# A two-layer decoder on one core: the first loads and the zeroing of row buffers change places in the DMA queue

## The diff under test

The weights are split: four stay in front (`mats`, `bcol`, `cst`, `brow`), and six, those of routing, of the shared expert and of the last selection, get a semaphore of their own, for which TensorE waits ahead of the routing matmul. The first group's inputs and context are issued between the two lots, and the zeroing behind both. The zeroing still has seven pieces, but each partition now writes one unbroken stretch of its buffer in each, where two of the seven wrote 192 of each row's 201 elements and one the other 9. The loop of SyncE over the groups is unrolled.

```diff
@@ pe_first
+            pe.wait_ge(sem("late_in"), 16 * N_WLATE)
             once(pe, sem("xT_ready"), 2 * g + 1, s)
@@ block.sync
             for dst, src in ((W[:], io["mats"]), (bcol[:], io["bcol"]), (cst[:], io["cst"]),
-                             (gate_w[:], io["gate_w"]), (ws1[:], io["ws1"]), (ws3[:], io["ws3"]), (ws2[:], io["ws2"]),
-                             (sel_w[:], io["sel_w"]),
                              (brow[:].rearrange("p n d -> p (n d)"),
-                              io["brow"].rearrange("n d -> (n d)").partition_broadcast(P)),
-                             (gate_b[:], io["gate_b"].partition_broadcast(P))):
+                              io["brow"].rearrange("n d -> (n d)").partition_broadcast(P))):
                 sp.dma_start(dst, src).then_inc(sem("w_in"), 16)
+            def inputs(g):
+                sp.dma_start(xTl, io["xT"][:, g * GW:(g + 1) * GW]).then_inc(sem("xT_in"), 16)
+                sp.dma_start(xl, x_in[:, g * GT:(g + 1) * GT, :]).then_inc(sem("x_in"), 16)
+            def context(g):
+                for j in range(2):
+                    sp.dma_start(ctx2[:, :, j, :], io["ctxT"][:, g * GW:(g + 1) * GW].rearrange("p (b k) -> p b k", b=GB))\
+                      .then_inc(sem("ctx_in"), 16)
+            inputs(0)
+            context(0)
+            for dst, src in ((gate_w[:], io["gate_w"]), (ws1[:], io["ws1"]), (ws3[:], io["ws3"]), (ws2[:], io["ws2"]),
+                             (sel_w[:], io["sel_w"]), (gate_b[:], io["gate_b"].partition_broadcast(P))):
+                sp.dma_start(dst, src).then_inc(sem("late_in"), 16)
             sp.wait_ge(sem("zero_ready"), 1)
-            for n, v in ((2, taken_rows[0:SLOTS, 0:3 * D // 2].rearrange("(c p n) w -> c p n w", c=2, p=P)),
-                         (GROUPS, made_rows.rearrange("(c p n) w -> c p n w", c=GROUPS, p=P))):
-                for c in range(n):
-                    w = v.shape[-1]
-                    sp.dma_start(v[c], yrows[:].rearrange("p n d -> p (n d)")[:, 0:v.shape[2] * w].rearrange("p (n w) -> p n w", w=w))\
-                      .then_inc(sem("zeroed"), 16)
-            sp.dma_start(taken_rows[:, 3 * D // 2:row].rearrange("(p n) w -> p n w", p=P),
-                         yrows[:].rearrange("p n d -> p (n d)")[:, 0:(SLOTS // P) * (row - 3 * D // 2)]
-                         .rearrange("p (n w) -> p n w", n=SLOTS // P)).then_inc(sem("zeroed"), 16)
-            with sp.Fori(0, GROUPS) as g:
+            zeros = yrows[:].rearrange("p n d -> p (n d)")
+            for buf in (taken_rows, made_rows):
+                flat = buf.rearrange("(p n) w -> p (n w)", p=P)
+                for at in range(0, flat.shape[1], GT * TOP0 * D):
+                    n = min(GT * TOP0 * D, flat.shape[1] - at)
+                    sp.dma_start(flat[:, at:at + n], zeros[:, 0:n]).then_inc(sem("zeroed"), 16)
+            for g in range(1, GROUPS):
                 sp.wait_ge(sem("in_used"), g * 2 + 2)
-                sp.dma_start(xTl, ...)
-                sp.dma_start(xl, ...)
+                inputs(g)
                 sp.wait_ge(R0("xr_done"), g * 2 + 2)
-                for j in range(2):
-                    sp.dma_start(ctx2[:, :, j, :], ...)
+                context(g)
@@ constants of the file
-N_WLOAD = 10
+N_WLOAD = 4
+N_WLATE = 6
```

More of the change, by code:

```diff
@@ L1135, in _ @@
             sp.sem_inc(sem("out_done"), 16)
-            n = 0
             for dst, src in ((W[:], io["mats"]), (bcol[:], io["bcol"]), (cst[:], io["cst"]),
-                             (gate_w[:], io["gate_w"]), (ws1[:], io["ws1"]), (ws3[:], io["ws3"]), (ws2[:], io["ws2"]),
-                             (sel_w[:], io["sel_w"]),
                              (brow[:].rearrange("p n d -> p (n d)"),
-                              io["brow"].rearrange("n d -> (n d)").partition_broadcast(P)),
-                             (gate_b[:], io["gate_b"].partition_broadcast(P))):
+                              io["brow"].rearrange("n d -> (n d)").partition_broadcast(P))):
@@ L1143, in _ @@
                 sp.dma_start(dst, src).then_inc(sem("w_in"), 16)
-                n += 1
-            assert n == N_WLOAD
-            sp.wait_ge(sem("zero_ready"), 1)
-            for n, v in ((2, taken_rows[0:SLOTS, 0:3 * D // 2].rearrange("(c p n) w -> c p n w", c=2, p=P)),
-                         (GROUPS, made_rows.rearrange("(c p n) w -> c p n w", c=GROUPS, p=P))):
-                for c in range(n):
-                    w = v.shape[-1]
-                    sp.dma_start(v[c], yrows[:].rearrange("p n d -> p (n d)")[:, 0:v.shape[2] * w].rearrange("p (n w) -> p n w", w=w))\
-                      .then_inc(sem("zeroed"), 16)
@@ L1159, in _ @@
+            sp.wait_ge(sem("zero_ready"), 1)
+            zeros = yrows[:].rearrange("p n d -> p (n d)")
[5 more added lines that the diff above has]
+            for g in range(1, GROUPS):
                 sp.wait_ge(sem("in_used"), g * 2 + 2)
-                sp.dma_start(xTl, io["xT"][:, bass.ds(g * GW, GW)]).then_inc(sem("xT_in"), 16)
@@ L1161, in _ @@
-                sp.dma_start(xl, x_in[:, bass.ds(g * GT, GT), :]).then_inc(sem("x_in"), 16)
+                inputs(g)
                 sp.wait_ge(R0("xr_done"), g * 2 + 2)
-                for j in range(2):
-                    sp.dma_start(ctx2[:, :, j, :], io["ctxT"][:, bass.ds(g * GW, GW)].rearrange("p (b k) -> p b k", b=GB))\
-                      .then_inc(sem("ctx_in"), 16)
+                context(g)
             sp.wait_ge(R0("xr_done"), 2 * GROUPS + 2)
@@ L1203, in _ @@
                 sp.wait_ge(R1("v_ready"), g * 8 + 4 * GROUPS)
-                for j in range(2):
-                    sp.dma_start(ctx2[:, :, j, :], io["ctxT"][:, g * GW:(g + 1) * GW].rearrange("p (b k) -> p b k", b=GB))\
-                      .then_inc(sem("ctx_in"), 16)
+                context(g)
                 if not g:
```

## What the kernel has to compute

```python
x = _layernorm(x + _L0_attn_ref(x, ...))               # self-attention, one head
x = _layernorm(x + _L0_xattn_ref(x, ctx, ctx, ...))    # attention to the context, 16 heads
x = _layernorm(x + _L0_ffn_ref(x, ...))                # 64 experts, 6 per token, at most 64 rows each, and a shared expert
x = _layernorm(x + _L1_attn_ref(x, ...))
x = _layernorm(x + _L1_xattn_ref(x, ctx, ctx, ...))
x = _layernorm(x + _L1_ffn_ref(x, ...))                # attention with relative positions, then 32 experts, 4 per token

# inside _L0_ffn_ref: rows of a slot that no token takes stay zero, and a token beyond the capacity adds nothing
xb = jnp.zeros((E, CAP, D)).at[se, pos].set(xf[tok], mode='drop')
y = jnp.zeros_like(xf).at[tok].add(contrib * wf[:, None])
```

## Baseline

| | before |
|---|---|
| time, median of 3 runs | 1132.3 us (1126.39 to 1133.49) |
| profiled execution: time, span | 1120.44 us, 1118.6 us |
| busy TensorE, VectorE, ScalarE, GpSimd | 799.2, 625.7, 373.2, 169.1 us |
| mean granted TensorE clock | 0.894 |
| chain that ended last: PE, DVE, DMA | 51%, 25%, 4% of the span |

### One profiled run, no edit

How to read it: one execution, slowest core, us unless ns; L and a number is a source line. 1 busy time by engine, 2 the same in 40 slices (tenths; PEclk the granted TensorE clock), 3 DMA queues, 4 the chain that set the end, 5 groups by cost and what they waited for, 6 DMA issues and landing times.

```text
span 1118.6 us, 16792 instructions
## 1 busy us (share of the span) xinstructions
PE 799.2 (71%) x5862; PEld 530.0 (47%) x5906; DVE 625.7 (56%) x1903; ACT 373.2 (33%) x722; POOL 169.1 (15%) x196
## 2 busy tenths in 40 slices
PE   0277787877747657676679687678697478697797
PEld 0145455454516524424456535455545355454575
DVE  1055645565502245455757577657568656658666
ACT  1043432425203314442235343126253125263232
POOL 0000624336173610000000000000000000000000
PEclk9999998999978979898889897689898589899699
DMA  9800101000038360071000072000054000033000
GB/s 257 211 20 1 50 1 38 1 20 1 2 102 235 102 226 1 1 259 42 0 1 2 0 229 82 2 1 1 1 184 119 9 1 1 1 112 114 10 1 10
DMA packets 50975, 68.50 MB, mean 61 GB/s; under 512 B 28444, under 2 KB 41370, under 8 KB 50011
## 3 DMA queue, kind: packets, MB, share of 16 engines
q1 hardware_dynamic: 43163, 65.79, 19.5%
q0 software_dynamic: 5632, 0.77, 0.5%
q10 hardware_dynamic: 2112, 1.05, 0.3%
HBM read 39.56 MB, written 39.26 MB: 70 GB/s over the span
## 4 chain that ended last, share of the span: by engine, by line
PE 51%; DVE 25%; issue 8%; ACT 5%; POOL 4%; DMA 4%; SPq 1%; DVEq 0%; POOLq 0%; ACTq 0%
PE PS L546 10%; PE PS L540 9%; PE PS L523 7%; DVE mx L927 4%; DVE work L928 4%; PE PS L422 3%; PE PS L407 3%; DVE acc L1060 3%; DVE work L925 3%; DMA land<-in_xT 3%; PE PS L387 2%; POOL rstd L1235 2%; PE PS L416 2%; PE PS L319 2%; ACT work L664 2%
## 5 line engine op out<-in xcount | busy, mean ns | idle before, releaser
L1060 DVE SCALAR_TENSOR_TENSOR acc<-PS,gate,acc 128x128 f32<-128x128 f32 x512 | 144.0, 344 | 131.8 <-PE PS L546 131.7
L546 PEld LDWEIGHTS PS<-late,land 128*128 128x128 f32 x1024 | 145.7, 209 | 106.1 <-issue 105.6
L546 PE MATMUL PS<-late,land 128*128 128x128 f32 x1024 | 149.4, 294 | 30.4 <-DVE acc L1060 30.3
L1235 POOL TENSOR_TENSOR rstd<-ve,half 128x2 f32<-128x2 f32 x64 | 43.9, 702 | 828.8 <-DVE ve L827 828.8
L523 PE MATMUL PS<-warm_b,ones_b 128*128 128x512 bf16 x476 | 148.1, 411 | 27.0 <-DMA yrows<-made_rows 17.4
L540 PE MATMUL PS<-xT,late 128*128 128x512 f32 x256 | 152.7, 683 | 18.8 <-ACT land L725 13.6
L725 ACT ACTIVATE land<-PS 128x512 f32<-128x512 f32 x128 | 77.0, 601 | 129.8 <-PE PS L540 129.4
L1242 POOL DMA_INDIRECT taken_rows<-tab,dest x96 | 93.9, 978 | 88.8 <-DVE dest L1000 61.1
L664 ACT ACTIVATE work<-work 128x1024 f32<-128x1024 f32 x48 | 51.1, 1064 | 140.6 <-DVE work L928 140.6
L416 PE MATMUL PS<-cst,work 128*128 128x128 f32 x384 | 55.4, 291 | 39.0 <-ACT work L664 39.0
L620 ACT ACTIVATE xT<-PS 128x256 f32<-128x256 f32 x48 | 18.5, 385 | 193.0 <-PE PS L319 193.0
(11 more groups left out here) (174 smaller groups left out, 1084.8 us busy)
## 6 DMA issues: line engine op xcount, KB each, us to landing
relbuf<-big SPq DMA_DIRECT2D x16, 1016.0 KB, 4.6
work<-in_w SPq DMA_DIRECT2D x24, 352.0 KB, 5.1
big<-relbuf SPq DMA_DIRECT2D x32, 256.0 KB, 4.2
made_rows<-yrows SPq DMA_DIRECT2D x4, 1536.0 KB, 18.4
yrows<-made_rows SPq DMA_DIRECT2D x8, 768.0 KB, 7.4
ctx<-in_ctxT SPq DMA_DIRECT2D x16, 256.0 KB, 7.5
late<-taken_rows SPq DMA_DIRECT2D x8, 402.0 KB, 6.8
taken_rows<-yrows SPq DMA_DIRECT2D x2, 1536.0 KB, 15.1
```

The costliest lines, as they stand in the source:

```text
L546: last = mm(PS[:, output[(e - 1) % n], t * D:(t + 1) * D], he[:, (e - 1) % 2, t * P:(t + 1) * P], values[:, e - 1, :], start=True, stop=True)
L1060: last = V.scalar_tensor_tensor(acc[:, t, :], PS[:, output[(e - 1) % n], t * D:(t + 1) * D], gate[:, t, e - 1:e], acc[:, t, :], ALU.mult, ...
```

## Timing with the edit

The edit saved 3.1% of the run time.

| | before | after |
|---|---|---|
| time, median of 4 runs each | 1130.24 us (1126.39 to 1133.49) | 1097.72 us (1085.91 to 1099.34) |
| ratio, 95% interval | | 0.9691 (0.9615 to 0.9767) |
| profiled execution: time, span | 1120.44, 1118.6 us | 1099.34, 1097.5 us |
| mean granted TensorE clock of it | 0.894 | 0.872 |

The medians differ by 32.5 us, the two profiled spans by only 21.1 us. The profiled execution of before was quicker than all the timed runs of its kernel, and that of after the slowest of its four, so the spans understate the change. Where time came and went is read from stretches, not from the two ends.

A forecast was written before the change was run, and what follows sets the result against it. The prediction took a DMA queue, with no engine working, to bound the kernel where the change acts. From 1132.3 us it took 37 us for the earlier start and added 1 us of contention: 1096 us, range 1088 to 1105.

The forecast's parts named there:

- The queue is the bound, and the order is the cure: Before the first projection: zeroing fills the DMA queue ahead of xT, idling TensorE until 49.59 us; reordering lands xT about 11.5 us.
- The start at 12 to 14 us, set by the weights, one matmul and the table of relative positions: First projection: weights land near 9.2 us, matmul and ScalarE work end near 12.3 us, so it starts at 12 to 14.
- The start moves the end one for one: First projection's earlier start: the 36 to 37 us removed all lie on the chain that sets the end.
- The unbroken pieces: Zeroing of the row buffers: 9360 KB take 23 us at 414 GB/s, and the slow tail at 30 GB/s goes.
- Nothing waits for the zeroing: First group: zeroing ends before 45 us; the scatter needs it only after the routing softmax, at about 67 us.
- What comes back: 1 us of contention, a group that "otherwise only shifts": Groups after the earlier start: 1 us allowed for contention; a group lasts 63.7 us and otherwise only shifts.

## Review

### Why the prediction was right, and where it missed

The main cause is the place of the first xT in the DMA queue. Before the change it stood behind the zeroing, and TensorE started its first projection at 49.59 us; ahead of the zeroing it starts at 12.31 us, and these 37.3 us lie on the chain that sets the end. The time fell from 1130.24 to 1097.72 us; 1096 us had been predicted. That the total came so close is in part luck: the sum began from 1132.3 us, 2.1 us more than the time before as measured in the end, and took off 36 us where the times differ by 32.5 us, and these two errors partly cancel.

- **The queue is the bound, and the order is the cure.** Right. With the order changed alone, and the zeroing in its old pieces, the kernel started 37.5 us earlier and took 1093.98 us against 1131.53 before it: the whole gain. The Trainium skill ("DMA: Bandwidth & Descriptors", section "Queues, rings and completion order") says that each DMA engine consumes the descriptors of a ring in order. The trace agrees: xT, issued behind the zeroing from 20.47 us on, let TensorE go only at 49.59 us.
- **The start at 12 to 14 us, set by the weights, one matmul and the table of relative positions.** Right: the weights were there at 8.97 us (9.2 predicted), the table was ready at 11.97 us (12.3 predicted), xT by about 10.2 us (11.5 predicted), and the projection was released by the table, not by xT.
- **The start moves the end one for one.** Right to within a few microseconds. With TensorE made to wait for the zeroing it started 26.6 us later than with the order alone changed, and took 27.4 us longer; beside the whole change with the zeroing issued late it started 26.7 us later and took 30.1 us longer. With the unbroken pieces alone it started 15.5 us earlier than before the change, and took 15.0 us less.
- **The unbroken pieces.** They were predicted to end the slow tail and to zero in 23 us; in the run that waited for them they took 25.2 us from the first issue (13.48 us) to landing. But once xT is ahead of them, their speed had no use here: the old pieces, ending past 50 us, delayed nothing that the time shows.
- **Nothing waits for the zeroing.** Right: the first scatter came at 79.21 us and had waited for its indices.
- **What comes back: 1 us of contention, a group that "otherwise only shifts".** This step missed, in kind and size. In the profiled executions the first group took 65.99 us instead of 63.21, the three behind it 3.1 us more. It was not contention: with the zeroing finished before TensorE began, the group still took 65.63 us, and with the zeroing held back to 30.53 us 65.78 us. It was TensorE's clock: 0.97 granted in place of 1.00, VectorE's busy time the same (35.73 and 35.70 us), TensorE's 2.8 us longer. Pairs of matmuls took 1.06 us until about 17.6 us, 5 us into the group, where they had been at 0.59 us from about 53 us on, 3.5 us into it; after a pause of 2.79 us at 25.7 us they took 1.06 us again, and before the change, after the same pause, 0.60 us. By the first matmul behind these slow pairs the group was 19.63 us in, where it had been 16.85 us in before: the whole 2.78 us. With the order alone changed, the pairs took 0.59 us after that pause although the zeroing ran beside them, and the clock fell after a later one, at 61.5 us, with 3 GB/s of traffic.

So of 37.3 us, 31.3 were left where the second loop begins. In that loop the profiled execution lost 10.2 us more, at a clock of 0.85 against 0.87. No run shows that this comes from the change: with the order alone changed the loop took 722.6 us, with the zeroing later 725.7, with the pieces alone and with TensorE held back 729.0 each, against 722.4 before it and 732.6 after. The profiled execution of before took 1120.44 us where its timed runs had 1126 to 1133; the medians, 32.5 us apart, lie near the 31.3 us. That they lie so near is partly luck as well: with the order alone changed the times differ by 37.6 us and the traces by 29.8 us at the start of the second loop, with the zeroing later by 40.3 and 32.0 us.

Left open: why the clock fell in some first groups and not in others. The start, early or late, does not settle it: groups that began at 12.0, 12.1, 12.3 and 38.7 us lost 2.3 to 2.8 us, those that began at 34.1 and 49.6 us did not, each seen in one profiled execution. The four that lost are the four with the new order, and their next three groups took 2.2 to 3.1 us more too; the two of the old order lost nothing in either. Whether the new order has a part in it or this is chance, six executions do not tell. Whether the whole change is slower or quicker than the order alone is also open; their ratios, 0.9691 and 0.9682, lie well inside each other's intervals.

### What to carry to other kernels

Look at what the first wait of the busiest engine waits for, and at all that stands ahead of that transfer in its queue: bulk work that is wanted late, such as clearing a buffer, goes behind what is wanted first. Making the bulk work faster was worth here what it shortened that wait, 15 us, and nothing that the runs could tell once it was out of the way. Work out what the moved transfer will be released by next (here a table, at 12.31 us), and do not put a few microseconds that come back down to contention before the clock's rows and the durations of single matmuls have been read.

### What the runs showed of the hardware

- An issue can block its queue's engine for long: behind the zeroing with its pieces of 192 and 9 elements a row, SyncE's issue of one 256 KB load lasted 21.43 us. Behind the unbroken pieces, with the same bytes ahead, it lasted 0.90 us, but the third and fourth load behind them then took 13.97 us to issue.
- 9360 KB of zeroing at 430 GB/s beside the first group left no mark on VectorE: it was busy for 35.73 us with the traffic and 35.66 us without.
- Pairs of matmuls that take 0.59 us took 1.06 us at the start of the first group in all six profiled executions, and in three of them again after the first group's pause of 2.79 us, where the granted clock after the change reads 0.53 to 0.61, near the lower of its two levels, 1.2 of 2.4 GHz. The Trainium skill ("TensorE: Matmul & The Clock Gate", section "Part 1: The HAM clock gate") says that an idle array runs at 1.2 GHz until its activity releases the other level; the durations at the start agree, and after the pause those of three executions do. In the first 6 us of the first group after the change, though, the granted clock reads 1.00 while most pairs take 1.06 us, so there the durations have to be read.
